# A four-stage graph network on one core: normalisations and small steps moved off VectorE, projections of the next group put into the attention tail, and a new merge order

### What does this kernel compute?

```python
x = _layernorm(x + L0(x, adj))    # sym-normalised graph convolutions on the first 25 nodes, five index sets, two layers
x = _layernorm(x + L1(x, adj))    # 8-head attention, log(adj + 1e-6) added to the scores, softmax, Wo, bo
x = _layernorm(x + L2(x, adj))    # relu(norm_adj @ (x @ W.T + b)), norm_adj from the degrees
x = _layernorm(x + L3(x, adj))    # five gated layers:
#   A = (adj != 0); m = h @ weight[l]; agg = A.T @ m
#   r = sigmoid(i_r + h_r); z = sigmoid(i_z + h_z); n = tanh(i_n + r * h_n)
#   h = (1 - z) * n + z * h
def _layernorm(x, axis=-1, eps=1e-05):
    m = jnp.mean(x, axis=axis, keepdims=True)
    v = jnp.var(x, axis=axis, keepdims=True)
    return (x - m) / jnp.sqrt(v + eps)
```

### What was edited?

- LayerNorm: VectorE keeps the statistics. The addition of epsilon goes to GpSimd, in front of the root that is already there. The normalisations of the third and fourth stage go to ScalarE, four activations of 128x128 with a scale and a bias for each group; VectorE makes the bias (-mean times the root) in one small step.
- The third stage's relu times dinv goes from VectorE (one 128x512) to ScalarE (four 128x128).
- The two small steps that make a degree safe (l0 and the third stage) go from VectorE to GpSimd.
- The semaphores of the statistics count each graph: the aggregate of a graph waits for its own statistics, not for those of all four.
- The preparation of the first stage (l0_prep) is cut into six steps, and the end of a gated layer and the division in attention into two steps each, between which MERGE can put other work.
- The next group's turn of x1, and its K, Q and V projections, are moved into the attention tail of the group ahead, in banks Q1, Q2, Q3; the turns u of the tail go to Q2 and Q3, and the turn on to Q1, each behind the evacuation of the projection that holds the bank.
- MERGE is new for all four engines.

```diff
 def attention_steps(half):
-    at = (1, half)
-    out = [(*at, "te", 0), (*at, "x1_t", 0), (*at, "qkv", 0)]
+    at, after = (1, half), (1 - half, 1 - half)
+    out = []
     for w in range(PAIRS):
         out += [(*at, "s", w)]
         for kind, j in (("max", 0), ("max", 1), ("t", 0), ("max", 2), ("t", 1), ("p", 0), ("max", 3), ("t", 2), ("p", 1),
                         ("t", 3), ("p", 2), ("p", 3)):
             out += [(*at, kind, BANKS * w + j)]
         out += [(*at, "a", w)]
-    return out + [(*at, "u", 0), (*at, "u", 1), (*at, "on", 0), (*at, "wo", 0)]
+    return out + [(*after, "te", 0), (*after, "x1_t", 0), (*after, "k", 0), (*at, "u", 0), (*after, "q", 0), (*at, "n", 0), (*at, "u", 1),
+                  (*after, "v", 0), (*at, "n", 1), (*at, "on", 0), (*at, "wo", 0), (*after, "x1_b", 0)]
...
-        return [(*pair, "l0_deg", 0), (*last, "x2", 0), *second, (*pair, "l0_prep", 0), (*end, "x1", 0),
+        return [(*pair, "l0_deg", 0), (*last, "x2", 0), *second, (*pair, "l0_dinv", 0), (*pair, "l0_mask", 0), (*pair, "l0_row", 0),
+                (*pair, "l0_turn", 0), (*pair, "l0_col", 0), (*pair, "l0_nat", 0), (*end, "x1", 0),
...
+            out += [(*before[:2], "he", before[2]), (*before[:2], "h_new", before[2])]
+                    (*new, "begin", 0), (*other, "out", 0), step("he"), step("h_new")]
...
+        def wait_next(eng, name, it, g):
+
+            if g + 1 < NG:
+                wait(eng, name, it, PER[name] // NG * (g + 2))
+            elif it + 1 < ITERS:
+                wait(eng, name, it + 1, PER[name] // NG)
...
+            def above(m, v):
+
+                return pool.tensor_scalar(v[:, :], m[:, :, 1], 1.0, LN_EPS, ALU.mult, ALU.add)
...
                 elif kind == "l0_add":
-                    wait(pool, "ln1", it, 3 * g + 3)
+                    wait(pool, "ln1", it, 2 * GB * (g + 1))
+                    above(mv[g][0], ve[g][0]).then_inc(S["ln1_eps"], 1)
+                    wait(pool, "ln1_eps", it, g + 1)
                     root(ve[g][0], rs[g][0]).then_inc(S["ln1_pow"], 1)
...
                 elif kind == "adj_t":
-                    wait(pool, "deg", it, 3 * g + 3)
+                    wait(pool, "deg", it, g + 1)
+                    pool.tensor_scalar(deg_z[g][:, :], deg[g][:, :], 0.0, None, ALU.is_equal).then_inc(S["deg_safe"], 1)
+                    wait(pool, "deg_safe", it, 2 * g + 1)
+                    pool.tensor_tensor(deg_s[g][:, :], deg[g][:, :], deg_z[g][:, :], ALU.add).then_inc(S["deg_safe"], 1)
+                    wait(pool, "deg_safe", it, 2 * g + 2)
                     root(deg_s[g], deg_p[g]).then_inc(S["deg_pow"], 1)
...
                 elif kind == "te":
                     wait(pool, "adj_t", it, g + 1)
+                    wait_before(pool, "p_t", it, g)
                     pool.tensor_scalar(cols(adjTe[g]), cols(adjT[g]), 1.0, ADJ_EPS, ALU.mult, ALU.add).then_inc(S["adj_te"], 1)
-                elif kind == "x1_t":
+                elif kind == "x1_b":
                     wait(pool, "x1", it, g + 1)
                     wait_before(pool, "y2", it, g)
...
+            def normalise(o, y, r, n):
+                for b in range(GB):
+                    ins = act.activation(o[:, b, :], y[:, b, :], ACT.Identity, bias=n[:, b:b + 1], scale=r[:, b:b + 1])
+                return ins
...
-                elif kind == "qkv":
+                elif kind == "k":
                     wait(act, "k_mm", it, g + 1)
                     for i in range(2):
-                        act.activation(km[g][:, :, i, :], Q[0][:, :].rearrange("p (b k) -> p b k", b=GB), ACT.Copy,
+                        act.activation(km[g][:, :, i, :], Q[2][:, :].rearrange("p (b k) -> p b k", b=GB), ACT.Copy,
                                        scale=slot_p[:, i:i + 1]).then_inc(S["k_t"], 1)
+                elif kind == "q":
                     wait(act, "q_mm", it, g + 1)
-                    act.activation(cols(qT[g]), Q[2][:, :], ACT.Copy).then_inc(S["q_t"], 1)
+                    act.activation(cols(qT[g]), Q[3][:, :], ACT.Copy).then_inc(S["q_t"], 1)
                 elif kind == "max":
                     wait(act, "s_neg", it, BANKS * PAIRS * g + k + 1)
                     j = k % BANKS
...
+                elif kind == "out":
+                    wait_g(act, "nm4", g, it, 1)
+                    act.wait_ge(out_done[g], (it + 1) * 16)
+                    normalise(x4[g], y4[g], rs4[g], nm4[g]).then_inc(SG["x4"][g], 1)
+
+                elif kind == "x3":
+                    wait_g(act, "nm3", g, it, 1)
+                    normalise(x3[g], y3[g], rs[g][2], nm3[g]).then_inc(SG["x3"][g], 1)
+
+                elif kind == "l2_agg":
+                    wait(act, "a_mm", it, g + 1)
+                    wait(act, "dinv", it, g + 1)
+                    if it + g > 0:
+                        wait(act, "y3", it + g - 1, 2 - g)
+                    for b in range(GB):
+                        ins = act.activation(a_r[:, b, :], M2[:, b * P:(b + 1) * P], ACT.Relu, scale=dinv[g][:, b:b + 1])
+                    ins.then_inc(S["a_relu"], 1)
+
...
-            def moments(at, y, st, m, v):
+            L0_PREPARED = ("l0_deg", "l0_dinv", "l0_mask", "l0_row", "l0_turn", "l0_col", "l0_nat", "l0_nat2")
+
+            def moments(y, st, m, mark, reach):
 
                 for b in range(GB):
-                    ins = dve.bn_stats(st[:, b, :], y[:, b, :])
-                at(ins, 1)
+                    mark(dve.bn_stats(st[:, b, :], y[:, b, :]))
                 for b in range(GB):
-                    ins = dve.bn_aggr(m[:, b, :], st[:, b, :])
-                at(ins, 2)
-                at(dve.tensor_scalar(v[:, :], m[:, :, 1], LN_EPS, None, ALU.add), 3)
+                    reach(b + 1)
+                    mark(dve.bn_aggr(m[:, b, :], st[:, b, :]))
 
             def front_norm(it, g, j, y):
                 name = f"ln{j}"
-
-                def at(ins, k):
-                    ins.then_inc(S[name], 1)
-                    if k < 3:
-                        wait(dve, name, it, 3 * g + k)
-
-                moments(at, y, stats[j - 1], mv[g][j - 1], ve[g][j - 1])
+                moments(y, stats[j - 1], mv[g][j - 1], lambda ins: ins.then_inc(S[name], 1),
+                        lambda k: wait(dve, name, it, 2 * GB * g + k))
 
             def last_norm(it, g):
-                def at(ins, k):
-                    ins.then_inc(SG["ln4"][g], 1)
-                    if k < 3:
-                        wait_g(dve, "ln4", g, it, k)
-
-                moments(at, y4[g], stats4[g], mv4[g], ve4[g])
+                moments(y4[g], stats4[g], mv4[g], lambda ins: ins.then_inc(SG["ln4"][g], 1), lambda k: wait_g(dve, "ln4", g, it, k))
+
+            def shift(o, m, r):
+                return dve.scalar_tensor_tensor(o[:, :], m[:, :, 0], -1.0, r[:, :], ALU.mult, ALU.mult)
 
             def normalise(o, y, m, r):
                 for b in range(GB):
@@ -619,31 +668,33 @@
 
             def steps(it, g, kind, k):
                 n = GB * g + k
-                if kind in ("l0_deg", "l0_prep"):
...
+                elif kind == "l0_dinv":
                     wait(dve, "l0_pow", it, 1)
-                    then(dve.scalar_tensor_tensor(cols(dinv0), cols(deg0), 0.0, cols(pow0), ALU.not_equal, ALU.mult))
-                    then(dve.tensor_tensor(dinv0m[:, :, :], dinv0[:, :, :], member_p[:, :].unsqueeze(1).broadcast_to([P, NG, NK]), ALU.mult))
-                    then(dve.tensor_tensor(a_row[:, :, :, :], a_i[:, :, :].unsqueeze(2).broadcast_to([P, NG, NK, NS]),
-                                           dinv0m[:, :, :].unsqueeze(3).broadcast_to([P, NG, NK, NS]), ALU.mult))
-                    then(dve.transpose(a_col[:, :, :, :].rearrange("p g k n -> p (g k n)"), a_row[:, :, :, :].rearrange("p g k n -> p (g k n)")))
+                    dve.scalar_tensor_tensor(cols(dinv0), cols(deg0), 0.0, cols(pow0), ALU.not_equal, ALU.mult).then_inc(S["l0_prep"], 1)
+                elif kind == "l0_mask":
+                    wait(dve, "l0_prep", it, 1)
+                    dve.tensor_tensor(dinv0m[:, :, :], dinv0[:, :, :], member_p[:, :].unsqueeze(1).broadcast_to([P, NG, NK]), ALU.mult)\
+                        .then_inc(S["l0_prep"], 1)
+                elif kind == "l0_row":
...
-                elif kind == "qkv":
+                elif kind == "v":
                     wait(dve, "v_mm", it, g + 1)
-                    dve.tensor_copy(vp[g][:, :, :, 0:DH], Q[3][:, :].rearrange("p (b h d) -> p b h d", b=GB, h=HEADS))\
+                    dve.tensor_copy(vp[g][:, :, :, 0:DH], Q[1][:, :].rearrange("p (b h d) -> p b h d", b=GB, h=HEADS))\
                         .then_inc(S["v_p"], 1)
                 elif kind == "max":
...
                 elif kind == "u":
                     wait(dve, "u_mm", it, PAIRS * g + k + 1)
-                    o4 = Q[1 + k][:, :].rearrange("p (a h d) -> p a h d", a=2, h=HEADS)
```

(94 more changed lines are left out.)

44 lines of the change are left out of this document (17 added, 27 removed).

### What does the profiler show before the change?

One profiled execution on the slowest core, in us unless ns is written; L12 is line 12 of the kernel. 1 busy time (PEld: TensorE's weight loads), 2 busy tenths in 40 slices (PEclk: granted clock), 3 DMA queues, 4 the chain that ended last, 5 costly groups with the idle time before them and its releaser, 6 DMA issues.

```text
span 1808.3 us, 33536 instructions
## 1 busy us (share of the span) xinstructions
PE 1652.4 (91%) x12060; PEld 1355.1 (75%) x12060; DVE 1485.2 (82%) x3979; ACT 1187.1 (66%) x2738; POOL 733.1 (41%) x619
## 2 busy tenths in 40 slices
PE   4779999999999989999998999999899999989885
PEld 3567788787877878777887877788787778877763
DVE  5576897979889797988979798897979889787864
ACT  1455677676667767666776766768676677766652
POOL 1133343535334353543435344343534434343431
PEclk8899999999999999999999999999999999999997
DMA  3000100101010010101001010100101010000000
GB/s 86 20 22 19 28 18 11 37 13 28 24 28 14 12 40 13 28 24 28 13 13 40 13 28 24 29 13 13 40 13 28 24 28 13 13 25 13 13 7 12
DMA packets 84798, 40.90 MB, mean 23 GB/s; under 512 B 10629, under 2 KB 84634, under 8 KB 84634
## 3 DMA queue, kind: packets, MB, share of 16 engines
q1 hardware_dynamic: 84250, 38.64, 7.7%
q10 hardware_dynamic: 384, 0.13, 0.0%
HBM read 30.36 MB, written 8.39 MB: 21 GB/s over the span
## 4 chain that ended last, share of the span: by engine, by line
PE 61%; DVE 23%; ACT 10%; issue 3%; SPq 0%; POOL 0%; DMA 0%; DVEq 0%; POOLq 0%; ACTq 0%
PE RA L869 12%; PE RB L869 11%; PE Q L836 7%; PE RT L1045 6%; ACT e_s L537 5%; PE RT L836 4%; DVE stats L590 4%; PE Q L972 3%; PE Q L1003 3%; PE M L904 2%; PE M L912 2%; DVE tr L759 2%; DVE mv L593 2%; PE Q L987 2%; PE Q L955 2%
## 5 line engine op out<-in xcount | busy, mean ns | idle before, releaser
L472 POOL TENSOR_TENSOR h_lo<-hT,h_hi 128x512 fp32r<-128x512 f32 x160 | 204.7, 1280 | 573.4 <-ACT h_hi L559 483.6
L537 ACT ACTIVATE e_s<-Q,s_ng 128x128 f32<-128x128 f32 x1024 | 297.1, 409 | 17.6 <-DVE s_ng L707 17.4
L440 POOL TENSOR_TENSOR rs<-ve,half_neg 128x4 f32<-128x4 f32 x128 | 148.4, 1159 | 318.6 <-DVE ve L595 318.6
L475 POOL TENSOR_TENSOR hd<-hT,nn 128x512 f32<-128x512 f32 x160 | 221.5, 1385 | 41.1 <-ACT nn L571 40.7
L707 DVE TENSOR_REDUCE s_ng<-Q 128x4 f32<-128x512 f32 x256 | 170.5, 683 | 17.3 <-PE Q L972 16.7
L565 ACT ACTIVATE tr<-RA,b_rz 128x512 f32<-128x512 f32 x160 | 114.8, 717 | 104.3 <-PE RA L869 104.3
L713 DVE TENSOR_TENSOR p_s<-Q,adjTe 128x512 f32<-128x512 f32 x256 | 172.3, 683 | 11.8 <-PE Q L836 11.5
L571 ACT ACTIVATE nn<-tr,wT 128x512 f32<-128x512 f32 x160 | 118.3, 740 | 89.7 <-DVE tr L759 88.7
L836 PE MATMUL Q<-ident,e_s 128*128 128x128 f32 x1024 | 156.5, 279 | 11.5 <-ACT e_s L537 11.4
L755 DVE SCALAR_TENSOR_TENSOR un<-tr,un 128x512 f32<-128x512 f32 x160 | 110.3, 689 | 66.1 <-ACT un L568 62.3
L869 PE MATMUL RB<-h_hi,whh_hi 128*128 128x512 f32 x320 | 145.6, 455 | 11.2 <-ACT tz L574 11.2
(11 more groups left out here) (186 smaller groups left out, 4167.2 us busy)
## 6 DMA issues: line engine op xcount, KB each, us to landing
adjn<-in_adj_dram SPq DMA_DIRECT2D x32, 256.0 KB, 2.9
xin<-in_x_dram SPq DMA_DIRECT2D x32, 256.0 KB, 3.4
adjr<-in_adj_dram SPq DMA_DIRECT2D x32, 256.0 KB, 3.2
out_dram<-x SPq DMA_DIRECT2D x32, 256.0 KB, 2.4
adjc<-in_adj_dram SPq DMA_DIRECT2D x128, 4.0 KB, 1.8
xs<-in_x_dram SPq DMA_DIRECT2D x120, 16.0 KB, 1.8
W1s<-in_L_gnn_W_dram SPq DMA_DIRECT2D x1, 640.0 KB, 4.3
W2s<-in_L_gnn_W_dram SPq DMA_DIRECT2D x2, 320.0 KB, 5.3
```

What stands on the lines that cost most here:

```text
L440: return pool.tensor_tensor(r[:, :], v[:, :], half_neg[:, 0, 0:GB], ALU.pow)
L472: pool.tensor_tensor(h_lo[g][:, :], hT[g][:, :], h_hi[g][:, :], ALU.subtract).then_inc(SG["h_lo"][g], 1)
L475: pool.tensor_tensor(hd[g][:, :], hT[g][:, :], nn[g][:, :], ALU.subtract).then_inc(SG["hd"][g], 1)
L537: ins = act.activation(e_s[:, j, c, :], Q[j][:, c * P:(c + 1) * P], ACT.Exp, bias=s_ng[:, j, c:c + 1])
```

### How long did it take before?

| | before |
|---|---|
| median of 3 runs | 1811.12 us (1809.5 to 1811.14) |
| profiled execution, own time | 1810.14 us |
| its span | 1808.3 us |
| TensorE (PE) matmuls busy | 1652.4 us (91%), 12060 instructions |
| VectorE (DVE) busy | 1485.2 us (82%), 3979 instructions |
| ScalarE (ACT) busy | 1187.1 us (66%), 2738 instructions |
| GpSimd (POOL) busy | 733.1 us (41%), 619 instructions |
| chain that ended last | PE 61%, DVE 23%, ACT 10% |

### Did it help?

The edit saved 2.4% of the run time.

The kernel after takes 1768.63 us (1766.36 to 1768.85, 4 runs) against 1811.13 us of the kernel before on the same chip: a ratio of 0.9763, 95% interval 0.9746 to 0.978. The profiled execution has a span of 1766.7 us.

A forecast was written before the change was run, and what follows sets the result against it. The prediction took PE as the bound, with its idle time, mostly in the attention tail, as what could be won: 43 us there, about 15 more elsewhere, about 15 back on ACT, so 1811 to 1768 us, range 1733 to 1806.

The forecast's parts named there:

- Where the limit lay: Steady stretches: PE's idle time, about 10 us in 200, some 80 us over the program, most of it in the attention tail.
- The sum: Whole kernel: 43 us won in the tail, about 15 us more elsewhere, about 15 us given back; 1811 to 1768 us.
- 43 us from these 57.4: Attention tail: three quarters of PE's waits for divided outputs (40.0 us) and their evacuation (17.4 us) are filled or vanish.
- 15 us more from waits for VectorE elsewhere: Outside those two tail waits: waits behind DVE's queue give about 15 us more.
- 15 us lost to new waits on the fuller ACT: ACT, going from 70% to about 80% busy: new waits on it take about 15 us back.
- The way to the other side: ACT's four-piece normalisations ahead of a tanh or exponential: 0.5 us at some 160 gated layers costs 80 us; 1848 us. Slower: 0.10.
- The relief of VectorE: From 300 to 1500 us, 82.5 us of 1200 leave DVE for 8 us of bias steps, net 6% of the stretch.

### Why was the prediction right: 1768 us forecast, 1768.63 measured?

**The main cause.** At the end of the attention of every second group, the tail, PE stood in each round of two groups for about 3.9 us (1.04 us for the evacuation of the outputs, 2.52 us for VectorE's division, 0.36 us for a normalised tile), and behind it PE ran for some 3 us at a lower clock (an estimate from the granted clock, which was 0.69 of full speed from 955 to 960 us). In the kernel after, the next group's V projection and six matmuls of a gated layer fill the place of the 2.52 us, the Q projection stands where those six stood, VectorE is early enough for the division, and the clock stays at 1.00. A round falls from 105.81 to 102.32 us: 2.20 us less idle time and 1.29 us less busy time for the same matmuls. That the clock is a cause and no mere sign was shown by itself: 24 idle transposes in this gap of the kernel before, some 2.6 us of useless work in a round, made the kernel faster, 1791.42 us for 1811.25.

**Where the limit lay: right.** The forecast put the gain into PE's idle time, 10 us in 200, and above all into the attention tail. PE's idle time in 200 us fell to 6.0 us, and the waits for the two tail tiles, 57.4 us in the whole execution, fell to 5.0 us.

**The sum: right by luck, as each of its terms was mis-sized.** The forecast was 43 us from these 57.4, 15 us more from waits for VectorE elsewhere, and 15 us lost to new waits on the fuller ACT. Measured were 52.4 us from the tail's two tiles and 5.0 us from the other waits for VectorE (42.6 to 37.6). The waits for ACT other than for the outputs rose by 25.0 us: 28.7 us of new ones for the evacuation of K and Q, as the tail's turns now use their banks, less 3.7 us in all the rest. That makes 32.4 us where 43 were forecast, and PE's idle time fell by 30.6 us. The other 11.0 us of the profiled spans are PE's busy time, that is the clock, for which the forecast had no term. They bring the gain to 41.6 us, beside the 43 forecast.

**The terms as prices that can be added: too simple.** ACT came to 81% busy, forecast about 80%. But in the old merge order (the order in which each engine takes its steps) the same move of VectorE's work made the kernel slower by 154 us (1965.26 us), and in the new order with VectorE's work put back it took 1852.39 us, 41 us above the kernel before. Each half of the change alone loses; together they gain 42 us. The relief is worth 84 us in the new order and costs 154 in the old.

**The way to the other side: right as a mechanism, though not in this order.** The forecast named ACT's normalisations, four pieces in a row, ahead of something that PE waits for, at 1848 us. With the old order that happens: a normalisation of 1.65 us stood on ACT in front of the evacuation of the outputs, and PE waited 1.70 us for it. In the other half the normalised tile itself came late and PE waited 2.2 us, as the bias for it was made behind the division on VectorE. With small steps and normalisations moved, and the relu left, the kernel took 1876.15 us. The new order makes that bias ahead of the division (0.15 us, at 940.69 us), and no wait of PE for a normalised tile of ACT is left from 300 to 1500 us.

**The relief of VectorE as a cause by itself: not seen in the old order.** With only the small steps moved to POOL the kernel took 1810.53 us against 1810.4: PE's idle time fell by 9.7 us in 1200 and its busy time rose by 9.6 us, with the clock at 0.97 for 0.98. VectorE's busy time fell by only 4.6 us in this run, and the larger moves loaded ACT as well, so a large relief without a cost elsewhere was not measured.

**What stays open.** How the 42 us divide between the projections in the tail and the new order. Taking the projections out of the tail's gap within the new order gave 2031.3 us and brought back the wait for the division (70.0 us in 1200) and a clock of 0.94, but it shifted the tail's steps against the gated layers too. The relu's move cost 89 us in the old order; its place on ACT, ahead of a tile of the gated layers for which PE then waited 25.2 us in 1200, is a part of that, and no run tried another place. The waits per graph were not tried by themselves. Why the first output comes 12 us later is not known.

### What carries over to other kernels?

Price a gap of TensorE with the clock behind it: read the granted clock in stretches of 5 us around the wait, and compare the duration of the same matmuls there and elsewhere; a gap of 3.9 us cost 1.3 to 1.6 us more. If nothing useful can be put there, idle transposes that end before the awaited tile are a cheap test of what the clock is worth. Work moved to an idler engine with an in-order queue gains only if its place in that queue is chosen anew, and the place of what makes its inputs too: a share of busy time (ACT 66%) tells neither whether the piece will stand behind a wait nor what will stand behind it. Before an idle stretch ahead of the moved piece is blamed, look up when its last input was ready: in the old order 5.18 us of standing ahead of a normalisation cost next to nothing, as its bias came 0.16 us after they had ended.

### What did the hardware show that was not expected?

**The clock fell behind gaps that were each short.** In the kernel before:

```profile
950.00:955.00 5.00, 2.49 (x14) 1.94 (x14) 4.76 (x25) 0.82 (x2) 2.78 (x3) 1.00 0.44 122
955.00:960.00 5.00, 3.75 (x19) 3.52 (x20) 4.03 (x16) 2.40 (x4) 2.27 (x3) 0.69 0.12 27
960.00:965.00 5.00, 5.00 (x28) 3.87 (x27) 4.79 (x16) 2.95 (x5) 2.06 (x2) 0.97 0.36 99
```

No wait was longer than 2.52 us, and PE was busy for 2.49 of the 5 us ahead of the fall to the lower of its two levels, 1.2 GHz. In the kernel after the three longest waits of the tail are 1.01, 0.78 and 0.39 us, and the clock didn't fall. The length of the waits doesn't tell the size of the fall: with only the small steps moved to GpSimd they were 0.72, 1.94 and 0.71 us, less in sum, and the clock from 955 to 960 us was 0.50. The Trainium skill, "TensorE: Matmul & The Clock Gate", section "What's actually happening", puts it so: "the default state is throttled, and activity releases the throttle." The run with the idle transposes agrees: activity without any use held the clock at 1.00.

**VectorE waited for whole instructions of GpSimd.** With only the small steps moved to GpSimd, the normalisations behind a tail took 1.83 us, while GpSimd's hd ran:

```profile
953.39 1.26 POOL L495 TENSOR_TENSOR hd<-hT,nn 128x512 f32<-128x512 f32 x1
953.69 1.83 DVE L646 TENSOR_SCALAR x<-y,mv,rs 128x128 f32<-128x128 f32 x4
```

Four of them take 1.10 us in the kernel before. It is not a general slowing: of the 276 from 300 to 1500 us, 252 take about 0.34 us as before, and 24, two in each round, take 1.05 and 1.45 us. Each of the 24 ran beside an hd or an h_lo of GpSimd and ended about 0.08 us after it. Their mean rose by this from 341 to 420 ns, and with it VectorE's busy time by 22.3 us (76.5 to 98.8), nearly all of the 27 us that had been taken away. In the kernel after the mean of the 92 that are left in this form is 420 ns as well: 80 take 0.34 us and 12 take 0.92 us. The Trainium skill, "SBUF — State Buffer", section "🔬 SBUF: two separate sides", says that the two share a pair of ports under an exclusive lock; the rows agree with a lock in that one waits until the other has ended, without showing the lock itself.
